# The softmax reciprocal row in bf16 instead of float32, ahead of its broadcast by TensorE

**Trace summary.** The page is one execution under the profiler, slowest core; times in us unless marked ns, Lnnn a source line. Parts: engine busy times, 40 slices in busy tenths (PEclk is TensorE's granted clock), DMA queues, the critical chain, the costliest instruction groups (busy, mean ns, idle before and its releaser), DMA issues. The chain is left out here.

```text
span 3371.3 us, 29986 instructions; the slowest of 8 cores (3356.7 to 3371.3 us)
## 1 busy us (share of the span) xinstructions
PE 2895.0 (86%) x10996; PEld 1091.0 (32%) x11188; DVE 784.9 (23%) x1052; ACT 860.9 (26%) x1164; POOL 35.6 (1%) x60
## 2 busy tenths in 40 slices
PE   2479767877888888799999999999999999999970
PEld 0134211111111111344444444444444444444420
DVE  4441442222122112111111111111111111111224
ACT  1122143444544553211111211121111111111100
POOL 0000000000000000000000000000000000000000
PEclk9679856555556555899999999999999999999955
DMA  8510100000000103211330233023303320330017
GB/s 153 94 29 1 25 0 25 0 13 13 1 0 25 24 2 51 50 24 27 50 51 15 37 50 50 6 45 51 50 1 50 51 40 11 50 50 1 1 45 254
DMA packets 79677, 127.86 MB, mean 38 GB/s; under 512 B 36142, under 2 KB 36270, under 8 KB 79282
## 3 DMA queue, kind: packets, MB, share of 16 engines
q0 software_dynamic: 33600, 75.50, 15.0%
q1 hardware_dynamic: 45938, 50.44, 5.0%
HBM read 176.26 MB, written 25.17 MB: 60 GB/s over the span
## 5 line engine op out<-in xcount | busy, mean ns | idle before, releaser
L829 PE MATMUL P<-xn_fm,w1g 128*128 128x512 bf16 x4024 | 891.4, 380 | 26.2 <-PEq L43 21.6
L858 PE MATMUL P<-w2g,h_sb 128*128 128x512 bf16 x4001 | 889.3, 379 | 5.0
L837 ACT ACTIVATE h_sb<-P,b_sb 128x512 bf16<-128x512 f32 x512 | 351.7, 687 | 1445.3 <-PE P L829 1445.3
L877 DVE SCALAR_TENSOR_TENSOR accum<-P,agate,accum 128x1024 f32<-128x1024 f32 x240 | 308.1, 1284 | 1379.8 <-PE P L858 1379.8
L829 PEld LDWEIGHTS P<-xn_fm,w1g 128*128 128x128 bf16 x4096 | 400.0, 98 | 509.7 <-issue 31.4
L858 PEld LDWEIGHTS P<-w2g,h_sb 128*128 128x128 bf16 x4096 | 400.8, 98 | 483.2
L676 ACT ACTIVATE p_sb<-P,cneg 128x1024 bf16<-128x1024 f32 x320 | 352.7, 1112 | 480.7 <-PE P L668 480.4
L697 PE MATMUL P<-p_sb,v_ext 128*65 128x512 bf16 x320 | 191.5, 598 | 123.8 <-DVE p_sb L684 65.4
L704 PE MATMUL P<-p_sb,v_ext 128*65 128x512 bf16 x320 | 194.6, 608 | 0.0
L684 DVE TENSOR_TENSOR p_sb<-p_sb,masks 128x1024 bf16<-128x1024 bf16 x128 | 87.9, 690 | 407.2 <-ACT p_sb L676 407.2
L668 PE MATMUL P<-q_fm,k_fm 64*128 64x512 bf16 x320 | 176.0, 610 | 0.0
(11 more groups left out here) (108 smaller groups left out, 947.7 us busy)
## 6 DMA issues: line engine op xcount, KB each, us to landing
w1g<-w POOLq DMA_DIRECT2D x16, 2048.0 KB, 18.3
w2g<-w POOLq DMA_DIRECT2D x16, 2048.0 KB, 28.8
xA<-x SPq DMA_DIRECT2D x4, 2048.0 KB, 26.9
attn_sc<-proj SPq DMA_DIRECT2D x16, 512.0 KB, 2.6
xrg<-x SPq DMA_DIRECT2D x4, 2048.0 KB, 10.9
arg<-attn_sc SPq DMA_DIRECT2D x4, 2048.0 KB, 15.8
y<-outr SPq DMA_DIRECT2D x16, 512.0 KB, 2.8
wqkv_bf<-w_qkv POOLq DMA_DIRECT2D x3, 2048.0 KB, 46.0
```

Source lines behind the costliest of these rows:

```text
L829: t.matmul(PH67[par][:, 0:512], w1g[buf][:, dc * 1024 + hc * 128:dc * 1024 + (hc + 1) * 128], xn_fm[:, dc * 2048 + tt * 512:dc * 2048 + (t ...
L837: s.activation(h_sb[tt % 2][:, hc * 512:(hc + 1) * 512], PH67[par][:, 0:512], AF.Gelu, bias=b1_sb[:, e_ * 32 + g_ * 8 + hc:e_ * 32 + g_ * ...
L858: pt=pt, st=st, sp=sp: t.matmul(pt[:, half * 512:(half + 1) * 512], h_sb[tt % 2][:, hc * 512 + ts4 * 128:hc * 512 + (ts4 + 1) * 128], w2g[ ...
L877: v.scalar_tensor_tensor(accum[:, tsg * 1024:(tsg + 1) * 1024], pt[:, 0:1024], agate[:, tsg * 4 + e_:tsg * 4 + e_ + 1], accum[:, tsg * 102 ...
```

**Timings so far.**

| what | value |
| --- | --- |
| time, median of 2 runs | 3,385.87 us (3,373.02 to 3,398.72) |
| the profiled execution's own time | 3,372.85 us |
| its span on the slowest core | 3,371.3 us |
| TensorE matmuls busy | 2,895.0 us (86%) |
| ScalarE busy, VectorE busy | 860.9 us, 784.9 us |
| 500 to 700 us: TensorE, VectorE, ScalarE busy | 155.65, 59.72, 85.77 us of 200; granted clock 0.56 |
| 900 to 1,100 us: the same | 162.73, 41.17, 93.21 us of 200; granted clock 0.59 |
| 1,100 to 1,300 us: the same | 175.45, 33.95, 103.00 us of 200; granted clock 0.50 |
| 1,500 to 2,000 us (FFN): TensorE busy | 497.26 us of 500; granted clock 1.00 |

**Computes.**

```python
xn = _layernorm(x, axis=-1)
# attention: 16 heads of 64, S = 2048, E = 1024
scores = jnp.einsum('bhqd,bhkd->bhqk', q, k) * scale
scores = jnp.where(causal, scores, -1e+30)
attn = jax.nn.softmax(scores, axis=-1)
out = jnp.einsum('bhqk,bhkd->bhqd', attn, v)
# then the output projection; the experts' FFN is added to it
x = x + _L0_attn_ref(xn, ...) + _L0_ffn_ref(xn, ...)
```

**Modification.** The reciprocal row `rbr` is kept in bf16, so ScalarE's last activation writes bf16, and the ones that it is multiplied with are the bf16 ones that the kernel already holds. Both operands of the broadcast matmul are then bf16; PSUM, the copy and the multiply stay in float32 as they were.

```diff
-    rbr0 = at("rbr0", [1, 512], F32, 180736)
-    rbr1 = at("rbr1", [1, 512], F32, 182784)
+    rbr0 = at("rbr0", [1, 512], BF16, 180736)
+    rbr1 = at("rbr1", [1, 512], BF16, 182784)
...
         v_rb = I("tensor", "ST", lambda t, head=head: t.matmul(
-            RBP[0:64, :], ones_f[0:1, 0:64],
+            RBP[0:64, :], ones_bf[0:1, 0:64],
             rbr[head % 2][0:1, :], start=True, stop=True))
```

**Predicted.** TensorE's in-order queue, at about half clock, was taken to set attention's pace. 64 broadcasts times 1.4 us is 90 us, from 3,372.85 us about 3,283 us; predicted 3,284 us, 8 times in 10 between 3,262 and 3,310.

**After the run.** The kernel now needs 2.4% less time.

The kernel with the change took 3,296.59 us (median of all its executions), the kernel before 3,377.01 us: about 80 us less. The ratio is 0.9763, with a 95% interval of 0.974 to 0.9786. The profiled executions took 3,372.85 us before and 3,295.41 us after. Executions in which the cores of one die ran at a lower clock than the other's are left out of the ratio and of everything that follows; of one experiment (half of the change) that leaves a single execution.

A forecast was written before the change was run, and what follows sets the result against it.

The forecast's parts named there:

- How long a broadcast is: TensorE's queue in attention: 1.89 us from float32 broadcast to next matmul, 0.40 us for bf16; each gives back about 1.45 us.
- Whether it lies on the path: Attention: each shorter broadcast is passed on, by 1.45 us in the queue, perhaps 1.25 to 1.45 us in the chain.
- both forms, the queue and the chain through copy and multiply: Turn-of-heads broadcast holds next scores (1.45 us); second precedes copy, multiply, next attention-value matmul (perhaps 1.25 to 1.45 us).
- The sum: All 64 broadcasts in attention: 64 times 1.4 us is 90 us, from 3,372.85 us to about 3,283 us.
- The strongest way to a smaller gain: 26 broadcasts' exponential waits (41.1 us) lengthen; other 38 give 55 us, about 3,318 us; chance of within 2%: 0.18.
- The clock: TensorE in attention: assumed to stay at its lower level, 0.50 to 0.59 granted from 500 to 1,300 us.

The follow-up runs named there:

- half of the change: Kernel before, ScalarE still writing the row in float32, TensorE multiplying bf16 ones with each float32's upper 16 bits: 3,295.6 us (one execution), 0.976 of the kernel before.

**Why the prediction was right, and where it was not.**

**Main cause.** The prediction was 3,284 us, 8 times in 10 between 3,262 and 3,310; the kernel took 3,296.59 us. The change is worth 80 us because each of the 64 broadcasts of the reciprocal row holds TensorE's in-order queue for about 1.33 us less, and 61 of them lie on the path. From the broadcast to the next scores 1.89 us went by with float32 and 0.56 us with bf16 (median of the trace's pairs). The stretch from the first broadcast to the last attention-value matmul, which holds 61 of them, shrank from 906.0 to 826.0 us, by 1.31 us for each. Issuing the float32 broadcast twice instead lengthened that stretch by 104.3 us, or 1.71 us for each of 61, and the kernel by 3.04% (2.84 to 3.24). With ScalarE still writing the row in float32 and only TensorE's operands in bf16, the kernel took 3,295.6 us (one execution), the time of the full change: ScalarE's write, 720 ns in either type, has no part in it.

**How long a broadcast is: the direction right, the size too large.** The prediction counted 1.45 us for each, taking 0.40 us as what a bf16 matmul holds the queue for, and added up with 1.4 us. That 0.40 us stood between two score matmuls, whose operands both have 64 rows. The broadcast has one row, and stands between operands of 128 and of 64 rows. Where the number of rows changes, 0.56 us lie between the starts: 0.56 us from an attention-value matmul (128 rows) to scores (64 rows), in the kernel before as well, against about 0.41 us between the two attention-value matmuls. The weight load goes with it: the second attention-value matmul's load starts with the matmul ahead of it, 0.40 us before its own matmul, while the broadcast's load starts only with its own matmul. The right neighbour for the sum was in the trace that the prediction read. With 1.31 us in place of 1.4 us, 64 broadcasts give 84 us and not 90 us.

**Whether it lies on the path: right for 61, not for the last three.** The prediction said that both forms, the queue and the chain through copy and multiply, pass a shorter broadcast on. They do: the copy starts 1.34 us earlier after the broadcast, and so does the next attention-value matmul. What it left out is the end of attention. The FFN's first matmul does not wait for TensorE alone; it waits at the boundary between two blocks of the program until the last of three 2 MB weight slabs, asked for by GpSimd behind the last attention-value matmul, has landed. On all eight cores, before and after, GpSimd's DRAIN at the boundary ended 0.21 us after that landing and the FFN's first matmul came 0.75 us after it. The distance from the last attention-value matmul to the FFN's first was 49.6 us with float32, 50.7 us with bf16 and 50.0 us with the float32 broadcast issued twice. With two of the slabs asked for behind the boundary it became 31.9 us with float32 and 28.65 us with bf16, and the difference between the two kernels from the first broadcast to the FFN grew from 78.9 to 82.9 us. So about 4 us of the change are hidden at the end.

**The sum, and some luck in it.** The rows that the prediction read give 1.89 - 0.40 = 1.49 us for each broadcast; it wrote 1.45 us and added up with 1.4 us. Both steps went towards the result, which was luck: 64 times 1.49 us is 95 us, which would have made about 3,277 us. Against the forecast of 90 us, the broadcast's length is missing 6 us and the three hidden broadcasts 4 us. The last slab took 1.1 us longer to land, and outside these stretches the spans differ by another 1.1 us, which is less than cores of one kernel differ there (1,993 to 2,001 us from the FFN's first matmul to the end). That leaves 78 us: the mean span fell by 77.8 us, and the profiled time by 77.4 us.

**The strongest way to a smaller gain did not come.** It was that time given back ahead of waits for the exponential only makes them longer. The waits were 41.1 us before, 41.6 us after and 41.4 us with the broadcast doubled, 26 of them each time. The reciprocal's exponential stands in ScalarE's queue behind the softmax's exponentials, these wait for scores, and the scores stand behind the turn's first broadcast in TensorE's queue: in the kernel after, a broadcast at 1,202.24 us, scores at 1,202.81 and 1,203.21 us, the softmax's exponentials from 1,203.99 us, the reciprocal's at 1,206.68 us, the second broadcast at 1,207.55 us. So the whole turn moves forward together.

**The clock.** That it would stay at its lower level was right: 0.57, 0.59 and 0.50 of full speed were granted in stretches of attention after the change, 0.56, 0.59 and 0.50 before.

**What to carry to other kernels.**

A matmul of one row held TensorE's queue as long as one of 128 rows with as many columns (0.56 us each to the next scores), and in float32 more than three times as long (1.89 us). Count a matmul's cost from its start to the next matmul's start, and take as the price of its replacement a neighbour that has the same change of rows. Whether a shorter instruction counts is read from the waits on either side: if they stay the same while everything moves, it counts in full. Then look at the end of the stage for something that starts from another event, here weight transfers that a block boundary waits for, since what is saved alongside it is not saved at all.

**What the runs showed of the hardware that was not expected.**

A float32 matmul of 512 columns shows as two passes, and costs the queue about as much as four bf16 matmuls: 1.73 to 1.76 us from one float32 broadcast to the next one, about 0.41 us between two attention-value matmuls in bf16, both at the lower clock, a factor of about 4.2. The Trainium skill, "FP8 and Floating Point Precision", section "TensorE Precision Notes", says that true FP32 takes four passes through the array. The trace agrees in the time, though it records two.

The block boundary waits for transfers that GpSimd asked for, even for those that the next stage does not need yet, and not for those of SyncE.
